# Handing 32 columns of a row recurrence from VectorE to GpSimd, and splitting the row inverse into 64-row matmuls

## The edit

In both phases VectorE does the vertical recurrence on columns 0 to 223 only. GpSimd does it on columns 224 to 255, in three operations for each row (multiply by the gate, subtract the input, clamp at zero), each on 32 columns and each waiting for the one before. It reads its gates from SBUF: ScalarE copies the 32 gate columns of a tile's two rows out of PSUM (`hold_gates`), into memory that earlier phases used for `xmodes`. VectorE waits for that copy before it starts a tile, and the clamp on ScalarE waits for the rows of both engines. GpSimd takes the columns of tile m + 1 ahead of its join of tile m. The row inverse of a tile becomes four matmuls with 64 rows of weights and 256 columns into two banks, where it was two with 128 rows and 512 columns into one; phase `d` then has one bank for the mix, where it had two.

```diff
@@ -1404,7 +1404,7 @@
-def phase_scans(pg, name, lines, gate_parts, stats, part, part_stored, turn, out=None):
+def phase_scans(pg, name, xmodes, lines, gate_parts, stats, part, part_stored, turn, out=None):
@@ -1428,10 +1428,12 @@
     GATE_BANKS = ((0, 1), (2, 3))
-    MIX_BANKS = (4, 5, 6) if last else (4, 5)
-    Y_BANKS = (6, 4, 5)
+    MIX_BANKS = (4, 5, 6) if last else (4,)
+    Y_BANKS = slice(5, 7)
     CARRY_BANK = 7
     BY_DVE = 4
+    BY_POOL = 32
+    WD = W - BY_POOL
     tiles = list(range(NT))[::-1] if last else list(range(NT))
@@ -1458,6 +1460,11 @@
         sts = sb("_sts", [P, 4])
+        spare = xmodes[:].rearrange("p b q r m -> p (b q r m)")
+        pool_gates = [spare[:, i * RF * BY_POOL:(i + 1) * RF * BY_POOL].rearrange("p (r w) -> p r w", r=RF)
+                      for i in range(2)]
+        pool_carry, pool_sum = (spare[:, (2 * RF + i) * BY_POOL:(2 * RF + i + 1) * BY_POOL] for i in range(2))
+        gates_held, pool_carried, pool_rows = (pg.sem(name + n) for n in ("_gates_held", "_pool_carried", "_pool_rows"))
         sts_in, wt_done = pg.sem(name + "_sts_in"), pg.sem(name + "_wt_done")
@@ -1473,9 +1480,6 @@
-        def y_bank(m):
-            return pg.ps[:, Y_BANKS[m if m < LEAD else 0]]
-
         def by_dve(m):
@@ -1501,7 +1505,7 @@
                         if g >= NT // XG - 2:
-                            sp.wait_ge(y_done, NT // 2)
+                            sp.wait_ge(y_done, RF * (NT // 2))
                         lines.load(sp, g)
@@ -1511,7 +1515,7 @@
-                        sp.wait_ge(y_done, m)
+                        sp.wait_ge(y_done, RF * m)
                         for dst, src in gate_parts.loads(1, parts_e):
@@ -1521,6 +1525,7 @@
                     sp.wait_ge(rows, NT * RF)
+                    sp.wait_ge(pool_rows, NT * RF)
                     for half in range(2):
@@ -1532,16 +1537,17 @@
                 def carry_of(at):
-                    return pg.ps[:, CARRY_BANK, (at % 2) * W:(at % 2 + 1) * W]
+                    return pg.ps[:, CARRY_BANK, (at % 2) * W:(at % 2) * W + WD]
...
                         return
-                    g = gate(m, 0)[:, r * W:(r + 1) * W]
+                    g = gate(m, 0)[:, r * W:r * W + WD]
                     pg.wait(dve, rows, at)
-                    prev = u[i][:, order[a - 1], :] if a else u[(m - 1) % ND][:, order[-1], :] if m else turn[:, :]
+                    prev = (u[i][:, order[a - 1], 0:WD] if a else u[(m - 1) % ND][:, order[-1], 0:WD] if m
+                            else turn[:, 0:WD])
                     if not last and at == 1:
@@ -1550,14 +1556,14 @@
                     i, r, at = m % ND, order[a], m * RF + a
-                    x = xs[tiles[m]][:, r, :]
+                    x = xs[tiles[m]][:, r, 0:WD]
                     if a == 0:
...
                     if not last and at == 0:
-                        op = nc.vector.tensor_scalar(u[i][:, r, :], x, -1.0, None, ALU.mult)
+                        op = nc.vector.tensor_scalar(u[i][:, r, 0:WD], x, -1.0, None, ALU.mult)
                     else:
                         dve.wait_ge(carried, at + 1 if last else at)
-                        op = nc.vector.tensor_tensor(u[i][:, r, :], carry_of(at), x, ALU.subtract)
+                        op = nc.vector.tensor_tensor(u[i][:, r, 0:WD], carry_of(at), x, ALU.subtract)
                     op.then_inc(rows, 1)
@@ -1595,7 +1601,7 @@
                         dve.wait_ge(pg.turned, 2 * 16)
-                    dve.wait_ge(gates_ready, m + 1)
+                    dve.wait_ge(gates_held, m + 1)
@@ -1630,10 +1636,39 @@
+                def rest_of_rows(m):
+
+                    i = m % ND
+                    pool.wait_ge(gates_held, m + 1)
+                    pg.wait(pool, clamped, m - ND + 1)
+                    for a in range(RF):
+                        r, at = order[a], m * RF + a
+                        x, g, dst = xs[tiles[m]][:, r, WD:W], pool_gates[m % 2][:, r, :], u[i][:, r, WD:W]
+                        prev = (u[i][:, order[a - 1], WD:W] if a else u[(m - 1) % ND][:, order[-1], WD:W] if m
+                                else turn[:, WD:W])
+                        if not last and at == 0:
+                            nc.gpsimd.tensor_scalar(dst, x, -1.0, None, ALU.mult).then_inc(pool_rows, 1)
+                            continue
+                        pg.wait(pool, pool_rows, at)
+                        steps = 2 * (at if last else at - 1)
+                        nc.gpsimd.tensor_tensor(pool_carry, prev, g, ALU.mult).then_inc(pool_carried, 1)
+                        pool.wait_ge(pool_carried, steps + 1)
+                        nc.gpsimd.tensor_tensor(pool_sum, pool_carry, x, ALU.subtract).then_inc(pool_carried, 1)
+                        pool.wait_ge(pool_carried, steps + 2)
+                        nc.gpsimd.tensor_scalar(dst, pool_sum, 0.0, None, ALU.max).then_inc(pool_rows, 1)
+
                 if not last:
...
                         input(m)
+                    pool.wait_ge(x_ready, 1)
+                else:
+                    pool.wait_ge(pg.turned, 2 * 16)
+                rest_of_rows(0)
                 for m in range(NT):
+                    if m + 1 < NT:
+                        if not last:
+                            pool.wait_ge(x_ready, m + 2)
+                        rest_of_rows(m + 1)
                     join(m)
@@ -1655,12 +1690,15 @@
-                    if m >= LEAD:
-                        pe.wait_ge(y_out, m)
+                    pg.wait(pe, y_out, m)
                     for half in range(2):
-                        mm = nc.tensor.matmul(y_bank(m)[half * (P // 2):(half + 1) * (P // 2)], lines.V[:, m, half, :],
-                                              pg.t("EW"), start=True, stop=True)
-                    mm.then_inc(y_done, 1)
+                        for r in range(RF):
+                            rows_r, bank = slice(r * 2 * M, (r + 1) * 2 * M), pg.ps[:, Y_BANKS.start + r]
+                            mm = nc.tensor.matmul(bank[half * (P // 2):(half + 1) * (P // 2), 0:W],
+                                                  lines.V[rows_r, m, half, :],
+                                                  pg.t("EW")[rows_r, r * W:(r + 1) * W], start=True, stop=True)
+                            if half == 1:
+                                mm.then_inc(y_done, 1)
@@ -1694,9 +1732,17 @@
             def _(act):
+                def hold_gates(m):
+
+                    act.wait_ge(gates_ready, m + 1)
+                    pg.wait(act, pool_rows, (m - 1) * RF)
+                    g = gate(m, 0).rearrange("p (r w) -> p r w", r=RF)[:, :, WD:W]
+                    nc.scalar.copy(pool_gates[m % 2], g).then_inc(gates_held, 1)
+
                 def clamp(m):
...
                     act.wait_ge(rows, m * RF + RF)
+                    act.wait_ge(pool_rows, m * RF + RF)
                     pg.wait(act, mixed, m - ND + 1)
@@ -1720,9 +1766,9 @@
                 def y_copy(m):
-                    act.wait_ge(y_done, m + 1)
+                    act.wait_ge(y_done, RF * (m + 1))
                     pg.wait(act, x_ready, m - 1)
-                    nc.scalar.copy(y[m % 2][:].rearrange("p r w -> p (r w)"), y_bank(m)).then_inc(y_out, 1)
+                    nc.scalar.copy(y[m % 2][:], pg.ps[:, Y_BANKS, 0:W]).then_inc(y_out, 1)
@@ -1744,8 +1790,12 @@
                     nc.scalar.mul(wt[:, 2:4, :], wt[:, 2:4, :], -1.0).then_inc(wt_done, 1)
+                hold_gates(0)
+                hold_gates(1)
                 clamp(0)
                 for m in range(NT):
+                    if m + 2 < NT:
+                        hold_gates(m + 2)
                     if m + 1 < NT:
@@ -1789,8 +1839,8 @@
         turn = ctx.enter_context(nc.sbuf_tensor("turn", [P, W], F32))
-        phase_scans(pg, "d", lines, gate_parts, stats3, part, part_stored, turn)
-        phase_scans(pg, "e", lines, gate_parts, stats3, part, part_stored, turn, out=out)
+        phase_scans(pg, "d", xmodes, lines, gate_parts, stats3, part, part_stored, turn)
+        phase_scans(pg, "e", xmodes, lines, gate_parts, stats3, part, part_stored, turn, out=out)
```

## The computation

```python
def step(prev, xs):
    xr, wr = xs
    new = jnp.maximum(wr * prev + xr, 0.0)
    return (new, new)
...
xH = jnp.moveaxis(inp, 2, 0)
uc = jnp.moveaxis(_dir_scan(xH, w_up[:-1]), 0, 2)
dc = jnp.moveaxis(_dir_scan(xH[::-1], w_down[::-1][:-1])[::-1], 0, 2)
...
ctx = jnp.concatenate([lc, rc, uc, dc], axis=1)
out = jnp.einsum('bkhw,ck->bchw', ctx, conv_w) + conv_b[None, :, None, None]
return jnp.maximum(out, 0.0)
```

## Where the time went without the edit

| what | us |
|---|---|
| median of three runs (lowest, highest) | 899.46 (897.02, 903.95) |
| the profiled execution, its time | 898.69 |
| its span on the slowest core, core 4 (all cores 880.5 to 896.9) | 896.9 |
| PE busy | 719.9 |
| DVE (VectorE) busy | 724.6 |
| ACT (ScalarE) busy | 437.7 |
| POOL (GpSimd) busy | 363.5 |

### Its profile

The page is one execution under the profiler, slowest core; times in us unless marked ns, Lnnn a source line. Parts: engine busy times, 40 slices in busy tenths (PEclk is TensorE's granted clock), DMA queues, the critical chain, the costliest instruction groups (busy, mean ns, idle before and its releaser), DMA issues. The chain is left out here.

```text
span 896.9 us, 9903 instructions; the slowest of 8 cores (880.5 to 896.9 us)
## 1 busy us (share of the span) xinstructions
PE 719.9 (80%) x2944; PEld 272.2 (30%) x2944; DVE 724.6 (81%) x1537; ACT 437.7 (49%) x730; POOL 363.5 (41%) x296
## 2 busy tenths in 40 slices
PE   2896565999999646678999999999587878787785
PEld 0333542343333124422222222222132222232321
DVE  2763361878786577479999999999799999999995
ACT  1334350158886754774444444444244545444444
POOL 0001000121121110005666666666356666666675
PEclk9877655899999958699999999999899999999999
DMA  8993804034359894921233443421234444444443
GB/s 230 297 287 119 255 1 105 7 99 100 100 118 252 235 276 148 339 72 41 77 118 134 148 154 129 145 90 71 100 101 134 143 139 141 141 141 141 140 142 107
DMA packets 73495, 128.14 MB, mean 143 GB/s; under 512 B 6240, under 2 KB 40800, under 8 KB 71136
## 3 DMA queue, kind: packets, MB, share of 16 engines
q1 hardware_dynamic: 73056, 127.49, 46.1%
q10 hardware_dynamic: 384, 0.00, 0.0%
HBM read 73.60 MB, written 53.74 MB: 142 GB/s over the span
## 5 line engine op out<-in xcount | busy, mean ns | idle before, releaser
L1617 POOL TENSOR_TENSOR e_ncx<-e_ncx,e_dx 128x510 f32<-128x510 f32 x64 | 81.2, 1268 | 52.1 <-DVE e_dx L1579 52.1
L1579 DVE TENSOR_TENSOR_SCAN d_dx<-ps,d_ncx 128x255 f32<-128x255 f32 x128 | 99.4, 776 | 0.0
L1625 POOL TENSOR_TENSOR images<-d_y,images 128x512 f32<-128x512 f32 x56 | 71.2, 1272 | 64.5 <-ACT d_y L1725 64.5
L1579 DVE TENSOR_TENSOR_SCAN e_dx<-ps,e_ncx 128x255 f32<-128x255 f32 x128 | 95.4, 745 | 0.0
L1705 ACT ACTIVATE d_cu<-d_u 128x512 f32<-128x512 f32 x63 | 39.7, 630 | 108.9 <-DVE d_u L1560 108.9
L1570 DVE TENSOR_TENSOR_SCAN d_ncx<-ps,images 128x256 f32<-128x256 f32 x112 | 88.5, 790 | 0.0
L1630 POOL TENSOR_TENSOR e_z<-e_z,images 128x512 f32<-128x512 f32 x56 | 71.1, 1269 | 37.1 <-ACT e_z L1731 37.0
L1705 ACT ACTIVATE e_cu<-e_u 128x512 f32<-128x512 f32 x64 | 40.1, 626 | 92.6 <-DVE e_u L1560 85.1
L1570 DVE TENSOR_TENSOR_SCAN e_ncx<-ps,images 128x256 f32<-128x256 f32 x112 | 83.2, 743 | 0.0
L1617 POOL TENSOR_TENSOR d_ncx<-d_ncx,d_dx 128x510 f32<-128x510 f32 x64 | 80.9, 1264 | 5.6 <-DVE d_dx L1579 5.6
L1652 PE MATMUL ps<-images,picks 96*128 96x512 bf16 x128 | 39.0, 388 | 51.2 <-DVE e_dx L1579 48.2
(11 more groups left out here) (201 smaller groups left out, 1314.4 us busy)
## 6 DMA issues: line engine op xcount, KB each, us to landing
images<-in_x SPq DMA_DIRECT2D x16, 1024.0 KB, 14.1
s_x<-images SPq DMA_DIRECT2D x16, 1024.0 KB, 8.5
s_part<-d_z SPq DMA_DIRECT2D x64, 256.0 KB, 2.0
images<-s_part SPq DMA_DIRECT2D x64, 256.0 KB, 3.0
out<-e_z SPq DMA_DIRECT2D x64, 256.0 KB, 3.2
images<-s_x SPq DMA_DIRECT2D x14, 1024.0 KB, 5.4
m_cf<-in_L_real SPq DMA_DIRECT2D x8, 512.0 KB, 8.2
m_cf<-in_L_imag SPq DMA_DIRECT2D x8, 512.0 KB, 9.7
```

The source lines that it names most:

```text
L1579: op = nc.vector.tensor_tensor_scan(line(dx[i][:, r, body]), line(gate(m, 1)[:, r * W:(r + 1) * W][:, body]), line(ncx[i][:, r, body]), 0. ...
L1617: nc.gpsimd.tensor_tensor(ncx[i][:, :, body], ncx[i][:, :, body], dx[i][:, :, body], ALU.subtract).then_inc(joined, 1)
L1625: nc.gpsimd.tensor_tensor(xs[m], y[m % 2][:], xs[m], ALU.subtract).then_inc(x_ready, 1)
```

## Forecast, written ahead of the run

VectorE was taken to bound both scan phases at 3.60 us a tile, and GpSimd after the change at 4.04; about 0.4 us a tile longer, 50 us in all, gave 899 + 50 = 949 us, range 885 to 985.

## On the chip

New time over old: 1.1081, so slower.

The changed kernel takes 996.87 us, the median of four runs (995.5 to 997.21); the kernel before took 899.87 us beside it (897.02 to 903.95). The ratio is 1.1081, 95% interval 1.1042 to 1.1119: slower by 97 us. The ratios and their intervals here leave out the executions in which the cores of one die ran at a lower granted clock, which take longer whatever the kernel (beside the last two experiments the kernel before took 915.95 and 916.71 us in such executions, and 899.44 us in the third).

The account below looks back on a forecast made before the run.

Parts of the forecast that it names:

- the step that GpSimd becomes slower than VectorE and sets the pace: Scan phases: GpSimd needs 4.04 us a tile, more than VectorE's 3.44, and sets the pace; slower by over 1% had chance 0.68.
- The path: Scan phases: a tile's clamp waits for GpSimd's columns and everything else follows the clamp, 0.4 us a tile longer.
- VectorE sets the pace of the kernel before: Both scan phases, 64 tiles each: VectorE is busy throughout with eight operations a tile, 3.60 us a tile.
- the forecast loss: Both scan phases: 0.4 us a tile longer, about 50 us in all.
- VectorE gains at most 0.16 us a tile: Four recurrence operations a tile shrink from 256 to 224 columns, at most 0.04 us each, 20 us over 128 tiles.
- Six small operations at 0.25 us each, hand-over included: GpSimd in the scan phases: six dependent operations of 32 columns add 1.5 us a tile.
- a hand-over of up to 0.13 us: From ScalarE's copy ending at 562.51 to GpSimd's start at 562.64: a hand-over costs up to 0.13 us.
- The two large operations at 2.53 us: GpSimd in the scan phases: two existing operations of about 1.27 us already take 2.53 of the 3.60 us a tile.
- Nothing added for the gate copy and the matmuls: ScalarE's gate copy has room and 64-row matmuls relieve TensorE, which does not set the pace; nothing added for either.
- the forecast's own terms: GpSimd's tile of 4.04 us, from 2.53 for large and 1.5 for small operations, against VectorE's 3.60 before.

Follow-up runs that it names:

- the last two experiments: Changed kernel with GpSimd's six small operations on memory of their own, unused, VectorE doing all columns: 992.85 us with their chain, 917.48 us made independent.

## Afterwards

### Why the prediction was wrong

The forecast was 949 us, in a range of 885 to 985; measured were 996.87 us. The direction was right, and so was the step that GpSimd becomes slower than VectorE and sets the pace; its size was not: the time moved by 97 us, where 50 were forecast. The path was only partly right. The forecast said that GpSimd holds the others because the clamp on ScalarE waits for its columns; with the clamp and VectorE freed of them the kernel still took 992.85 us. By the waits in the traces what holds the others is the join, which stands behind the small operations in GpSimd's order: the mix waits for it, the result copy for the mix, and VectorE for the gate copy behind that.

**The main cause.** GpSimd, which each tile of the scan phases already used for two operations of 1.27 us, got six dependent ones of 32 columns on top and became slower than VectorE: 4.39 us a tile in phase e, without a wait for another engine, where the kernel before ran at 3.79. With two small operations a tile in place of six, and all other parts of the change in place, the kernel took 894.1 us. With the six kept, but their results used by nobody and VectorE doing all columns, it took 992.85 us. So it is the time that the chain of six takes on GpSimd, and not what waits for its results.

**VectorE sets the pace of the kernel before: right, but at a pace read too fast.** The forecast took 3.60 us a tile for both phases, from a count of operations in 80 us that includes those cut by its edges. From start to start phase d ran at 3.65 us, and phase e at 3.79, since VectorE has a ninth operation in every fourth tile there. This made the forecast loss too large by some 15 us (64 tiles of 0.05 and 64 of 0.19).

**VectorE gains at most 0.16 us a tile: right.** The 224-column operation holds the engine for 0.28 us where the 256-column one held it for 0.32. With two small operations on GpSimd in place of six a tile of phase d took 3.51 us, where it took 3.65 before. The gain never showed in the changed kernel, since VectorE waits there.

**Six small operations at 0.25 us each, hand-over included: the step that failed.** They took 0.33 us each from start to start, 1.95 us a tile and not 1.5. Over 128 tiles that is 58 us more. The nearest row before, a GpSimd copy of 32 columns at 209 ns, had one input. The new ones have durations of 252 ns (two inputs) and 283 ns, and some 0.07 us to the dependent next one. Made independent, the six took 0.22 us each, and the kernel 917.48 us, against 992.85 with the chain on the same chip: the dependence alone costs 75 us. The forecast had named 209 ns and a hand-over of up to 0.13 us, together 0.34 and so close to what was measured, but took 0.25 without a reason for the lower sum.

**The two large operations at 2.53 us: slightly too much.** Their starts are 1.21 to 1.23 us apart, 2.44 us in all, as they overlap; 12 us the other way over 128 tiles. The Trainium skill, "Perfetto Trace Analysis", in its part on the GPSIMD engine instruction, says to time GpSimd by the spacing of starts and not by the reported duration; this case's rows bear that out in both directions, 1.21 us for a duration of 1.26 and 0.33 us for one of 0.25.

**Nothing added for the gate copy and the matmuls: right to within 5 us.** All of the change without GpSimd's part took 908.01 us against 902.91, ratio 1.0056 (1.0011 to 1.0101). In the changed kernel more came to the ends of the phases. VectorE's row of waits, 88 us on ScalarE's gate copy in the changed kernel, is not the cause: that copy comes late because ScalarE's order holds it behind the mix, which waits for GpSimd's join. The passage from phase d to e became 10.5 us longer, and the end 3 us. Part of the passage is seen in the traces: VectorE's first operation of phase e waits for a gate copy that stands behind the transfer of the statistics, 10.64 us idle without GpSimd's part where it was 6.19, and 16.97 in the changed kernel. The rest is read from the changed kernel's trace and not tested: the last tiles' mixes come one after another through the single bank, at a lower granted clock (0.74 between 680 and 700 us).

**A last part wasn't thought of.** In phase d the changed kernel runs at 4.50 us a tile and not at 4.39. There the input operation waits for ScalarE's copy, which stands behind the clamp, which waits for the small operations; this ring (clamp 0.63, copy 0.57, input 1.22 and small operations 1.95 us, and the hand-overs) is a little longer than GpSimd's own work. With the clamp freed of the small operations phase d ran at 4.38 us a tile. With the join moved into that ring, ahead of the small operations, a tile of phase d took 5.70 us and the kernel 1077.17 us, while phase e stayed at 4.39 us.

Roughly summed: the forecast's own terms give 4.04 less 3.60, or 0.44 us a tile and 56 us, which it rounded to 0.4 and 50. To the 56 come 58 for the small operations, less 12 for the large, less 15 for VectorE's pace before, 7 for the ring in phase d (64 tiles of 0.11), and 13 for the passage and the end: 107 us, against 98 between the two profiled spans. The phases' first tiles, in which VectorE still runs ahead of GpSimd, account for some of the difference: over the first eight of phase e VectorE took 3.75 us each (705.96 to 737.83 us).

### What to carry to other kernels

Before work moves to an engine that is off the critical path, add up that engine's tile by starts, not by durations, and count new operations by number first: here each cost 0.33 us as a link of a chain and 0.22 us alone, and only 0.05 us of it went away with three quarters of the columns. An engine that waits longest for a neighbour isn't thereby held by that neighbour; follow the wait to the engine whose timeline has no wait in it. And when two engines wait for each other in a ring across tiles, the order within an in-order engine decides what lies in the ring.

### What the runs showed of the hardware

- GpSimd operations of 32 columns of float32: 252 ns with two inputs, 283 ns with one input and a constant; at 8 columns 201 to 204 and 233 ns. So about 2 ns a column, on a base near 0.19 and 0.22 us (an estimate from the two widths).
- The distance between starts on GpSimd was below the duration for independent neighbours (0.22 us for 0.26) and above it for dependent ones (0.33 us for 0.25).
- VectorE's recorded durations can grow without its pace changing. In the kernel before, a 256-column scan in phase d is recorded with 0.84 us and a carry with 0.56, and in the kernel with all of the change but GpSimd's part with 0.68 and 0.40; the starts lie 0.32 us apart in both, with VectorE busy all the time in both. Why, no run here shows.
